# Recurrent products of split weights and a split state: two column halves in PSUM, or one sum

### What is the reference?

```python
# x: (64, 128, 512); cond: (64, 512); layer 0: Wx, Wh (512, 2048); layer 1: Wx, Wh (512, 512)
def lstm(x, h0, Wx, Wh, b):
    xz = einsum('ntd,dk->ntk', x, Wx) + b
    def step(carry, xz_t):
        prev_h, prev_c = carry
        ai, af, ao, ag = split(xz_t + prev_h @ Wh, 4, axis=1)
        next_c = sigmoid(af) * prev_c + sigmoid(ai) * tanh(ag)
        next_h = sigmoid(ao) * tanh(next_c)
        return (next_h, next_c), next_h
    ...
def rnn(x, h0, Wx, Wh, b):
    xw = einsum('ntd,dh->nth', x, Wx) + b
    def step(h_prev, xw_t):
        h_next = tanh(xw_t + h_prev @ Wh)
        return h_next, h_next
    ...
x = x + lstm(x, cond, L0_Wx, L0_Wh, L0_b)
x = x + rnn(x, cond, L1_Wx, L1_Wh, L1_b)
```

### Which lines change?

The products of the hi weights with the two halves of the state went by one matmul of 128 columns into two column halves of PSUM, and VectorE added the halves. Now each of the two is a matmul of 64 columns, and all twelve matmuls of a chunk add into the same 64 columns. VectorE's addition of the halves falls away, with its buffers and semaphores. The three PSUM tiles are halved (`ps_rnn` keeps a whole bank, half of it unused), and the prologue's projections get two banks of their own, `ps_first`, where they used `ps_fo`.

```diff
-        ps_ig = psum("ps_ig", [P, 2 * C, 2, N])
-        ps_fo = psum("ps_fo", [P, 2 * C, 2, N])
-        ps_rnn = psum("ps_rnn", [P, C, 2, N])
+        ps_ig = psum("ps_ig", [P, 2 * C, N])
+        ps_fo = psum("ps_fo", [P, 2 * C, N])
+        ps_rnn_bank = psum("ps_rnn", [P, 2 * C, N])
+        ps_rnn = ps_rnn_bank[:, 0:C, :]
         ps_proj = [psum(f"ps_proj{i}", [P, 512]) for i in range(2)]
+        ps_first = [psum(f"ps_first{i}", [P, 512]) for i in range(2)]
...
-            def add_products(z, z_lo, products, unscale, inputs, lo_ready, count, ready):
-
-                nc.vector.scalar_tensor_tensor(z_lo[:, :, :], products[:, :, 1, :], unscale, inputs,
-                                               ALU.mult, ALU.add).then_inc(lo_ready, 1)
-                dve.wait_ge(lo_ready, count)
-                nc.vector.scalar_tensor_tensor(z[:, :, :], products[:, :, 0, :], unscale,
-                                               z_lo[:, :, :], ALU.mult, ALU.add).then_inc(ready, 1)
+            def add_products(z, products, unscale, inputs, ready):
+
+                nc.vector.scalar_tensor_tensor(z[:, :, :], products[:, :, :], unscale, inputs,
+                                               ALU.mult, ALU.add).then_inc(ready, 1)
...
             def recurrent_products(result, weights, columns, parts):
 
-                for k in range(C):
-                    hi, lo = (w[:, k, columns:columns + P] for w in weights)
-                    both, upper = parts[:, k, :, :].rearrange("p v n -> p (v n)"), parts[:, k, 0, :]
-                    whole, first = result.rearrange("p v n -> p (v n)"), result[:, 0, :]
-                    if k < C - 1:
-                        nc.tensor.matmul(whole, hi, both, start=(k == 0), stop=False)
-                        nc.tensor.matmul(first, lo, upper, start=False, stop=False)
-                    else:
-                        nc.tensor.matmul(first, lo, upper, start=False, stop=False)
-                        last = nc.tensor.matmul(whole, hi, both, start=False, stop=True)
+                terms = [(k, w, v) for k in range(C) for w, v in ((0, 0), (0, 1), (1, 0))]
+                for n, (k, w, v) in enumerate(terms):
+                    last = nc.tensor.matmul(result, weights[w][:, k, columns:columns + P], parts[:, k, v, :],
+                                            start=(n == 0), stop=(n == len(terms) - 1))
                 return last
```

More of the change, by code:

```diff
@@ L151, in build @@
         ident = sb("ident", [P, P])
-        z_lo_ig, z_ig = sb("z_lo_ig", [P, 2 * C, N]), sb("z_ig", [P, 2 * C, N])
-        z_lo_fo, z_fo = sb("z_lo_fo", [P, 2 * C, N]), sb("z_fo", [P, 2 * C, N])
+        z_ig, z_fo = sb("z_ig", [P, 2 * C, N]), sb("z_fo", [P, 2 * C, N])
         gate_i, gate_g, gate_f, gate_o = (sb(f"gate_{g}", [P, W]) for g in "igfo")
@@ L162, in build @@
         h_parts = sb("h_parts", [P, C, 2, N], F16)
-        rnn_z_lo, rnn_z = sb("rnn_z_lo", [P, C, N]), sb("rnn_z", [P, C, N])
+        rnn_z = sb("rnn_z", [P, C, N])
         rnn_h = sb("rnn_h", [P, W])
@@ L190, in build @@
         rnn_unscale_h, rnn_unscale_first = sb("rnn_unscale_h", [P, 1]), sb("rnn_unscale_first", [P, 1])
-        ps_ig = psum("ps_ig", [P, 2 * C, 2, N])
-        ps_fo = psum("ps_fo", [P, 2 * C, 2, N])
-        ps_rnn = psum("ps_rnn", [P, C, 2, N])
+        ps_ig = psum("ps_ig", [P, 2 * C, N])
+        ps_fo = psum("ps_fo", [P, 2 * C, N])
+        ps_rnn_bank = psum("ps_rnn", [P, 2 * C, N])
+        ps_rnn = ps_rnn_bank[:, 0:C, :]
         ps_proj = [psum(f"ps_proj{i}", [P, 512]) for i in range(2)]
+        ps_first = [psum(f"ps_first{i}", [P, 512]) for i in range(2)]
         ps_turn = psum("ps_turn", [P, C, P])
[L200 to L203, removed]
+        prologue_banks = ps_proj + ps_first
+        ps_h0 = ps_rnn
+        ps_bias = ps_ig[:, 0, 0:M0 + C]
         PIECES_TO = {"wx0": G, "wh0": 2 * G, "wx1": 2 * G + C, "wh1": 2 * G + 2 * C}
@@ L236, in build @@
         ig_done, fo_done, rnn_done = sem("ig_done"), sem("fo_done"), sem("rnn_done")
-        z_lo_ready = sem("z_lo_ready")
-        rnn_z_lo_ready = sem("rnn_z_lo_ready")
         z_ig_ready, z_fo_ready = sem("z_ig_ready"), sem("z_fo_ready")
@@ L672, in lstm_step @@
                 dve.wait_ge(ig_done, t + 1)
-                add_products(z_ig, z_lo_ig, ps_ig, unscales[:, 0:1], xz[k.parity][:, 0:2 * C, here],
-                             z_lo_ready, 2 * t + 1, z_ig_ready)
+                add_products(z_ig, ps_ig, unscales[:, 0:1], xz[k.parity][:, 0:2 * C, here], z_ig_ready)
                 if k.first:
@@ L680, in lstm_step @@
                 dve.wait_ge(fo_done, t + 1)
-                add_products(z_fo, z_lo_fo, ps_fo, unscales[:, 1:2], xz[k.parity][:, 2 * C:4 * C, here],
-                             z_lo_ready, 2 * t + 2, z_fo_ready)
+                add_products(z_fo, ps_fo, unscales[:, 1:2], xz[k.parity][:, 2 * C:4 * C, here], z_fo_ready)
                 if k.first:
@@ L724, in rnn_sum @@
                 dve.wait_ge(rnn_done, r + 1)
-                add_products(rnn_z, rnn_z_lo, ps_rnn, (rnn_unscale_first if first else rnn_unscale_h)[:, :],
-                             rxz[:, :, q * N:(q + 1) * N], rnn_z_lo_ready, r + 1, rnn_z_ready)
+                add_products(rnn_z, ps_rnn, (rnn_unscale_first if first else rnn_unscale_h)[:, :],
+                             rxz[:, :, q * N:(q + 1) * N], rnn_z_ready)
             def rnn_state(r):
@@ L889, in rnn_products @@
                 for m in range(C):
-                    last = recurrent_products(ps_rnn[:, m, :, :], wh1, m * P, rnn_parts)
+                    last = recurrent_products(ps_rnn[:, m, :], wh1, m * P, rnn_parts)
                 last.then_inc(rnn_done, 1)
@@ L943, in blocks @@
                             for m in chunks:
-                                last = recurrent_products(result[:, m - chunks[0], :, :], wh0,
+                                last = recurrent_products(result[:, m - chunks[0], :], wh0,
                                                           GATE_COLUMNS[m], h_parts)
```

### What did one profiled run look like?

One profiled execution on the slowest core, in us unless ns is written; L12 is line 12 of the kernel. 1 busy time (PEld: TensorE's weight loads), 2 busy tenths in 40 slices (PEclk: granted clock), 3 DMA queues, 4 the chain that ended last, 5 costly groups with the idle time before them and its releaser, 6 DMA issues.

```text
span 1826.9 us, 63063 instructions
## 1 busy us (share of the span) xinstructions
PE 1775.2 (97%) x28821; PEld 1681.6 (92%) x28821; DVE 1215.8 (67%) x2695; ACT 819.4 (45%) x1761; POOL 19.3 (1%) x45
## 2 busy tenths in 40 slices
PE   3899999999999999999999999999999999999997
PEld 2789999999999999999999999999999999999996
DVE  5876666666666666666666666666666666666656
ACT  3544444444444444444444444444444444444443
POOL 0100000000000000000000000000000000000000
PEclk9999999999999999999999999999999999999999
DMA  6200000000000000000000000000000000010001
GB/s 210 71 13 2 25 25 25 25 19 9 25 25 25 25 8 20 25 25 25 25 2 25 25 25 25 25 3 25 25 26 25 25 2 25 25 25 14 14 2 37
DMA packets 15907, 48.23 MB, mean 26 GB/s; under 512 B 2244, under 2 KB 2264, under 8 KB 15640
## 3 DMA queue, kind: packets, MB, share of 16 engines
q1 hardware_dynamic: 15560, 44.06, 8.3%
q10 hardware_dynamic: 80, 0.13, 0.0%
HBM read 27.40 MB, written 16.78 MB: 24 GB/s over the span
## 4 chain that ended last, share of the span: by engine, by line
PE 92%; DVE 6%; issue 1%; ACT 1%; POOL 0%; DVEq 0%; POOLq 0%; ACTq 0%
PE ps_proj L847 43%; PE ps_ig L858 9%; PE ps_fo L858 9%; PE ps_ig L859 5%; PE ps_fo L859 5%; PE ps_rnn L858 5%; PE ps_ig L862 3%; PE ps_fo L862 3%; PE ps_rnn L859 2%; PE ps_ig L861 2%; PE ps_fo L861 2%; PE ps_rnn L862 2%; PE ps_turn L879 2%; PE ps_turn L870 1%; PE ps_rnn L861 1%
## 5 line engine op out<-in xcount | busy, mean ns | idle before, releaser
L847 PE MATMUL ps_proj<-x_hi,wx_hi 128*128 128x256 f16 x2016 | 550.7, 273 | 10.0 <-DVE wx_lo L593 9.2
L847 PE MATMUL ps_proj<-x_lo,wx_hi 128*128 128x256 f16 x2016 | 550.7, 273 | 0.0
L847 PE MATMUL ps_proj<-x_hi,wx_lo 128*128 128x256 f16 x2016 | 550.7, 273 | 0.0
L858 PE MATMUL ps_ig<-h_parts,wh_hi 128*128 128x128 f16 x3072 | 356.8, 221 | 5.1 <-DVE wh_lo L593 3.4
L858 PE MATMUL ps_fo<-h_parts,wh_hi 128*128 128x128 f16 x3072 | 354.6, 220 | 0.0
L859 PE MATMUL ps_ig<-h_parts,wh_lo 128*128 128x64 f16 x3072 | 353.0, 193 | 0.0
L859 PE MATMUL ps_fo<-h_parts,wh_lo 128*128 128x64 f16 x3072 | 351.1, 193 | 0.0
L858 PEld LDWEIGHTS ps_ig<-h_parts,wh_hi 128*128 128x128 f16 x3072 | 288.6, 98 | 6.4 <-issue 3.6
L858 PEld LDWEIGHTS ps_fo<-h_parts,wh_hi 128*128 128x128 f16 x3072 | 287.6, 98 | 0.0
L859 PEld LDWEIGHTS ps_ig<-h_parts,wh_lo 128*128 128x128 f16 x3072 | 275.1, 98 | 0.0
L859 PEld LDWEIGHTS ps_fo<-h_parts,wh_lo 128*128 128x128 f16 x3072 | 274.1, 98 | 0.0
(11 more groups left out here) (128 smaller groups left out, 3657.6 us busy)
## 6 DMA issues: line engine op xcount, KB each, us to landing
x_rows<-in_x SPq DMA_DIRECT2D x64, 256.0 KB, 4.1
out<-arena SPq DMA_DIRECT2D x64, 256.0 KB
arena<-in_Wx SPq DMA_DIRECT2D x5, 1024.0 KB, 10.4
arena<-in_Wh SPq DMA_DIRECT2D x5, 1024.0 KB, 14.2
h_rows<-in_h ACTq DMA_DIRECT2D x1, 128.0 KB, 2.5
bias_rows<-in_b SPq DMA_DIRECT2D x3, 2.0 KB
bias_rows<-in_b SPq DMA_DIRECT2D x1, 4.0 KB
```

The source lines that it names most:

```text
L847: last = nc.tensor.matmul(result, weights[w][:, k, columns:columns + P], moving(v, k), start=(n == 0), stop=(n == len(terms) - 1))
L858: nc.tensor.matmul(whole, hi, both, start=(k == 0), stop=False)
```

### What were the times without the change?

| what | value |
|---|---|
| time, median of 3 | 1827.1 us |
| the profiled execution's own time, and its span | 1828.81 us, 1826.9 us |
| busy: TensorE matmul, weight load | 1775.2 us (97%), 1681.6 us (92%), 28821 instructions of each |
| busy: VectorE, ScalarE | 1215.8 us (67%), 819.4 us (45%) |
| granted TensorE clock, mean | 0.997 |
| chain that ended last, by engine | PE 92%, DVE 6%, issue 1%, ACT 1% |
| one addition L639 of `z_ig` or `z_fo`, of `rnn_z` | 751 ns, 484 ns |
| first addition L636 of `z_lo_ig` or `z_lo_fo`, of `rnn_z_lo` | 747 or 748 ns, 481 ns |
| 60 projection matmuls of 256 columns from 902.86 us, in the chain | 6.55 us |
| waits of TensorE for others, 130 to 1760 us | none listed |

### What did the forecast say?

TensorE was taken to bound the kernel nearly everywhere, at the rate its matmuls stream. Added matmuls cost 22.5 us in blocks 1 to 30, VectorE gives back 5 us: net 17.5 us slower, 1844.5 us, range 1839 to 1850.

### Did it help?

The kernel now needs 1.2% more time.

The kernel got slower: the median is 1848.45 us (1847.3 to 1849.09, 4 runs) against 1826.98 us before, a ratio of 1.0116 with a 95% interval of 1.0099 to 1.0134, or 21.5 us more. The two profiled executions lie 19.4 us apart (spans 1846.3 and 1826.9 us), because that of before was one of its longer ones (1828.81 us against a median of 1826.98 us). TensorE's granted clock was 0.997 in both.

The account below looks back on a forecast made before the run.

Parts of the forecast that it names:

- twelve 64-column matmuls in the last block of the old trace: Last block's input products, same order hi, hi, lo: ten triples take 0.87 us, 87 ns each, 348 ns per chunk.
- a fit over 64, 128 and 256 columns: TensorE's matmul streams: 2.5 ns fixed per matmul, so four more are about 10 ns per chunk.
- 9.5 ns a chunk: Recurrent matmuls of blocks 1 to 30: 2400 chunks make 22.5 us more (19 to 25), in full on the path.
- What VectorE gives back: First and last blocks, where TensorE waits for VectorE: one addition less of each pair gives back 5 us (3 to 7).
- three waits for VectorE: First and last blocks: TensorE waits 5.1, 1.4 and 2.4 us in all, the only places where the dropped addition counts.
- about 1.3 us a step: Last block: TensorE becomes the limit after about 1.3 us a step are gained.
- The net of 17.5 us: Whole kernel: 22.5 us more matmul time less 5 us given back, 17.5 us slower; chance of slower 0.90.
- two matmuls with the same weights in a row run closer: Rival, recurrent chunks: a triple takes no more than the pair's 85 ns, about 1822 us; chance of faster 0.06.
- A limit on the supply of instructions: Rival, recurrent stretches: half as many instructions again could make their supply a limit; no size or separate chance given.

### Why was the prediction right?

**The main cause: the same columns in more matmuls.** A matmul with its weight load costs about 2.5 ns beside its columns, and the change makes four more in each of 2560 chunks on an engine that is the limit almost everywhere. The kernel before with its wide matmuls split, and nothing else changed in the sums, took 1854.91 us, 27.6 us more than before: 2.7 ns for each of 10240 matmuls (2.4 to 2.9 by the interval). The kernel before with one addition less and its matmuls kept took 6.3 us less. Together the two make 21.3 us, and the change cost 21.5. In the changed kernel 96 matmuls take 2.80 us, 350 ns a chunk against 340 before. Splitting quite other matmuls, the projection's 256 columns into twice 128, cost 18.5 us for 7440 matmuls on the path, 2.5 ns each. That the cost is the same at 64 and at 128 columns rules out that it hangs on short matmuls or on loads without room. How it is shared between a matmul and its load stays open.

**Where the rate was read.** The prediction took it from twelve 64-column matmuls in the last block of the old trace, with the same order of weights: 348 ns a chunk, and by a fit over 64, 128 and 256 columns about 2.5 ns per matmul. It chose 9.5 ns a chunk, which for 2400 chunks is 22.8 us and not the 22.5 that it wrote. The start times of the matmuls give 10.0 ns a chunk (340.0 before, 350.0 after), and blocks 1 to 30 got 24.5 us longer. The fit was the better of its two readings, since start times with two decimals leave several ns of doubt on a chunk.

The Trainium skill, "TensorE: Matmul & The Clock Gate", section "Back-to-back issue gap", gives the columns at 2.4 GHz plus 2.5 ns as the gap of a single matmul, which would be 29.2, 55.8 and 109.2 ns here; the traces agree with it in a stream (29.2, 55.8 and 109.2 ns for 64, 128 and 256 columns). The same section gives a stream of loads and matmuls of 128 columns about 81 ns each; the measured 55.8 ns decides.

**What VectorE gives back.** The prediction said 5 us (3 to 7), only at the two ends. One addition less, with the eight matmuls kept, made the kernel 6.3 us faster (1821.02 us; 4.2 to 9.3 by the interval), and 6.5 us lie between twelve matmuls with two additions and with one. Of the three waits for VectorE that the prediction named, that for the LSTM's new state (1.4 us) went, that for the RNN's (5.1 us) fell to 2.8, and the last, of 2.4 us at the end, stayed at 2.3. Two waits for ScalarE near the start, 2.0 us in all, which it didn't count, went too; they are gone in the kernel with one addition and the old matmuls as well. That makes 5.8 us of waiting less. Between blocks 1 and 30 TensorE waited for nobody before and after, so 244 us less of VectorE work are worth some 6 us. The chain of the changed kernel in block 0 shows how TensorE became the limit there:

```profile
74.01 2.80 PE ps_ig L848 x96
76.81 2.80 PE ps_fo L848 x96
79.61 5.24 PE ps_proj L840 x48
84.85 2.80 PE ps_ig L848 x96
```

There is no gap left, and from gate to gate a step takes 10.95 us (78.84 to 89.79 us) where it took 11.39 before the change (81.99 to 93.38 us). In the last block the prediction's "about 1.3 us a step" was too much: steps 1 to 2 and 2 to 3 got 0.8 and 0.4 us shorter (11.90 and 11.49 us to 11.13 and 11.08); with the old matmuls kept they got 0.9 and 0.7 us shorter. The chain there after the change, still with VectorE in it:

```profile
1816.65 1.41 PE ps_rnn L848 x48
1818.06 0.03 issue
1818.09 0.48 DVE rnn_z L634
1818.57 0.34 DVE f_times_c L687
1818.94 0.42 DVE cell L690
1819.36 0.21 DVE rnn_parts L724
1819.60 0.44 DVE rnn_parts L727
1820.04 0.05 issue
1820.09 1.57 PE ps_rnn L848 x48
```

Two RNN steps follow each other within one LSTM step, and between them TensorE has too little else to do to cover VectorE's five operations: it waits up to 0.8 us for `rnn_parts`. The larger gain came at the start, which the prediction didn't size by itself.

**The sum.** The net of 17.5 us was low by 4 (21.5 measured, 18.1 to 24.5 by the interval). Two terms of the cost were too small: 10.0 ns a chunk in place of 9.5, and the 160 chunks of the first and last blocks, which pay too but weren't counted (1.6 us). With them the split costs 25.6 us, not 22.5. The 6.3 us given back, for 5, cancel a part of that, which leaves 19.3; the last 2 us lie within what these medians can tell apart. The range, 1839 to 1850 us, held the 1848.45.

**The rivals.** That two matmuls with the same weights in a row run closer was wrong: each has its own load, and 96 of them, two thirds of them hi, take 2.80 us, 29.2 ns each, on the line of the other widths. A limit on the supply of instructions doesn't show: TensorE runs the recurrent stretches at that rate without a gap. That additions into the same 64 columns are slower is refuted by the 2.80 us that 96 matmuls into two banks in turn took.

### What carries over to other kernels?

Where TensorE's stream is the limit, count matmuls as well as columns: every matmul that loads its own weights cost about 2.5 ns beside its columns here, at 64 columns and more, so merging two that share weights into one of twice the width is worth that much each, and a split has to bring back more on the path. Look in the old trace for matmuls of the new shape in a stream, and take the distance between their starts, over as many as there are, since the duration of one (193 ns here) says nothing of it. Work taken from an engine is worth only the waits that it ended, here 6 of 244 us.

### What did the runs show of the hardware that was not expected?

- Matmuls with a weight load each don't get cheaper in proportion below some width. With the lower weights' matmuls cut to 32 columns a chunk took 434 ns, 25 ns for a short one by subtraction, where columns and fixed cost would be 16 ns. The kernel took 2061.07 us, so cutting 10240 matmuls to 32 columns cost 212.6 us, where cutting as many to 64 had cost 27.6: nearly eight times as much. The Trainium skill, "TensorE: Matmul & The Clock Gate", section "Back-to-back issue gap", gives 1 to 64 columns about 25 ns as a floor of issue; the runs agree at 32 columns, and at 64 show 29.2 ns.
- What a weight load that no matmul uses costs depends on its neighbour. With one added ahead of each pair of matmuls, 10240 of them cost 217.6 us, 21 ns in the mean, though the record of each lasts 98 ns like any other. By the start times, one that shared a 64-column matmul with the load of the next matmul cost about 28 ns, and one that shared a 128-column matmul with it about 2 ns. Whether the floor at 32 columns has to do with the loads or with something else of the matmul wasn't separated.
